# Value products in the third shared PSUM bank, a reordered setup, and a new slot table, in a fused attention and stencil kernel

### What does this kernel compute?

```python
emb = silu(sin_emb(timestep)) @ W_ada + b_ada
scale, shift = split(emb[:, None, :], 2)
x = ln(src) * (1 + scale) + shift
q, k, v = heads(x @ Wq + bq), heads(x @ Wk + bk), heads(x @ Wv + bv)
scores = where(src_mask, -inf, q @ k.T / 4 + attention_bias)
x = x + merge(softmax(scores) @ v) @ Wo + bo
h = ln(x) * g2 + beta2
x = x + gelu2(h @ W1 + b1) @ W2 + b2        # gelu2(a) = a * sigmoid(1.702 a)

Af, Bf = A_grid * x, B_grid * x             # 2 and 3 products with fixed grids
df = -(grad(Af[0], rows) + grad(Af[1], columns)) + 0.5 * (grad2(Bf[0], rows)
      + grad2(Bf[1], columns) + 2 * grad(grad(Bf[2])))
out = maximum(x + df * dt, 0)
```

### Which lines change?

The value products write M2 in place of M0 from the second item on, at slot 10 in place of 8. The stencil matrices and grids are loaded in the second item, and their setup goes there too: the edge coefficients stay on VectorE, the full-grid ones go to GpSimd. The bias that is folded through W1 is computed at the end of TensorE's prologue, in place of after slot 5 of the first item. The split of the second half of the first item's queries and keys goes to a buffer of its own. The slots of all engines are given anew. Cut to its core:

```diff
-AT_SP = {"src": 23, "mask": 7, "scatter": [10, 31], "bias": [11, 24, 6, 7], "store": 20}
-AT_POOL = {"power1": 0, "mask": 18, "power2": 15, "x2b": 28, "one_plus_tanh": [20, 24, 26, 27],
-           "g low": [25, 27, 30, 30], "u low": 12, "products": 11, "u1": 12, "u2": 5, "sides": 18, "side_sum": 18,
-           "centre_sum": 20}
-AT_PE = {"x.T": 13, "qk": [18, 28], "v": 8, "rec.T": 3, "rec spread": 6, "wo": 11, "h.T": 16,
-         "ffn1": [18, 19, 22, 26], "ffn2": [28, 33, 33, 35], "stencil": 14}
-AT_ACT = {"x.T": 12, "qk": [15, 28], "rec.T": 0, "rec spread": 5, "h.T": 13, "x": 1, "h": 13,
-          "tanh": [17, 19, 22, 25], "gelu high": [20, 22, 25, 28], "relu": 25}
-AT_DVE = {"norm1": 1, "x split": 13, "qk split": [19, 30], "v": 7, "rec": 0, "context": 6, "x2": 12, "h split": 15,
-          "gelu": [21, 23, 24, 26], "u high": 10, "edges": 5, "edge sums": 8, "z": 25, "x3": 35}
+AT_SP = {"src": 20, "mask": 5, "scatter": [11, 30], "bias": [11, 20, 6, 7], "store": 18}
+AT_POOL = {"power1": 1, "mask": 14, "power2": 15, "x2b": 31, "one_plus_tanh": [21, 24, 26, 27],
+           "g low": [25, 27, 30, 30], "u low": 14, "products": 4, "u1": 9, "u2": 7, "sides": 18, "side_sum": 19,
+           "centre_sum": 23}
+AT_PE = {"x.T": 13, "qk": [18, 28], "v": 10, "rec.T": 3, "rec spread": 6, "wo": 11, "h.T": 17,
+         "ffn1": [18, 20, 22, 26], "ffn2": [28, 33, 33, 35], "stencil": 14}
+AT_ACT = {"x.T": 13, "qk": [15, 27], "rec.T": 0, "rec spread": 6, "h.T": 14, "x": 2, "h": 13,
+          "tanh": [17, 19, 22, 25], "gelu high": [20, 23, 27, 28], "relu": 23}
+AT_DVE = {"norm1": 1, "x split": 14, "qk split": [19, 31], "v": 10, "rec": 0, "context": 9, "x2": 13, "h split": 15,
+          "gelu": [20, 22, 24, 26], "u high": 10, "edges": 5, "edge sums": 8, "z": 23, "x3": 35}
...
-        sten_raw = (x2, x2b)
+        sten_raw = (u1, u2)
...
+        qk_first = xT[:, 1]
+
+        def scattered(c, i):
+
+            return (i + 1) * (16 * 4 * PARTS)
+
...
                 load_weight(4)
+                sp.wait_ge(s_xn, 2)
+                load_src(1)
                 sp.wait_ge(s_zero, 3)
                 sp.wait_ge(s_qhl, 1)
                 scatter(sp, 0, (0,))
                 sp.wait_ge(s_cur, 1)
                 load_bias(0, 1)
-                sp.wait_ge(s_xn, 2)
-                load_src(1)
                 load_weight(3)
                 sp.wait_ge(s_qhl, 2)
-                scatter(sp, 1, (0, 1))
+                scatter(sp, 1, (0, 1), from_=qk_first)
...
-                            if i == 0:
-                                (load_w2, load_grids)[gr - 2]()
+                            if i == 0 and gr == 2:
+                                load_w2()
+                            if i == 1 and gr == 2:
+                                sp.wait_ge(s_w2, len(w2_raw))
+                                load_grids()
...
+            def grid_coefficients(h):
+
+                def link(ins):
+                    ins.then_inc(s_grid, 1)
+
+                if h == 16:
+                    pool.wait_ge(s_edge, 1)
+                    link(pool.tensor_scalar(gA0, gA0, -2.0, 1.0, ALU.mult, ALU.mult))
+                    link(pool.tensor_tensor(gL, gC, gR, ALU.add))
+                if h == 17:
+                    pool.wait_ge(s_grid, 2)
+                    link(pool.tensor_tensor(gR, gC, gR, ALU.subtract))
+                    link(pool.tensor_scalar(gL, gL, 0.5, 1.0, ALU.mult, ALU.mult))
+                if h == 19:
+                    pool.wait_ge(s_grid, 4)
+                    link(pool.tensor_scalar(gR, gR, 0.5, 1.0, ALU.mult, ALU.mult))
+                    link(pool.tensor_scalar(gC, gC, -1.0, 1.0, ALU.mult, ALU.mult))
+                    pool.wait_ge(s_grid, 6)
...
                 qk_product(0, 0, 1, M0)
+                folded_bias()
 
             def folded_bias():
+                pe.wait_ge(s_cur, 1)
                 pe.wait_ge(ld_w[4], 16)
                 pe.wait_ge(ld_c, 16 * 8)
                 for f in range(NF):
...
                     if att and h == AT_PE["v"]:
+                        Mv = M0 if zero else M2
                         if zero:
                             pe.wait_ge(s_split, 3)
-                        pe.wait_ge(s_qkf, (i + 1) * 4)
+                            pe.wait_ge(s_qkf, (i + 1) * 4)
+                        if i >= 2:
+                            pe.wait_ge(s_x3, i - 1)
                         for t in range(NT):
                             for k in range(NC):
-                                last = split_mm(M0[:, t, :], [xT[:, par, a, k, t * P:(t + 1) * P] for a in (0, 1)],
+                                last = split_mm(Mv[:, t, :], [xT[:, par, a, k, t * P:(t + 1) * P] for a in (0, 1)],
...
                     if post and h == AT_PE["wo"]:
-                        if att:
-                            pe.wait_ge(s_vev, i + 1)
+                        pe.wait_ge(s_vev, 1)
+                        pe.wait_ge(s_qkf, (i + 1) * 4)
...
                                 pe.wait_ge(s_w2, len(w2_raw))
+                                pe.wait_ge(s_vev, 2)
...
                     if sten and h == AT_PE["stencil"]:
+                        pe.wait_ge(s_vev, i + 1)
                         pe.wait_ge(s_ulo, (i - 1) * 2)
...
+            def stencil_setup(h):
+
+                if h == 25:
+                    act.wait_ge(ld_g, 16 * 7)
+                if h in (25, 27):
+                    act.activation(sten_w[:, (h - 25) // 2], sten_raw[(h - 25) // 2][:], ACT.Copy)
...
                 dve.wait_ge(s_xTf, (i + 1) * 2)
+                if i == 1:
+                    dve.wait_ge(scat[1], scattered(1, 0))
...
                 dve.wait_ge(s_qkf, i * 4 + 2 * c + 2)
-                if c == 1:
-                    dve.wait_ge(scat[0], (i + 1) * (16 * 4 * PARTS))
-                elif not (i == 0):
-                    dve.wait_ge(scat[1], i * (16 * 4 * PARTS))
-                dve.tensor_copy(qk[:, 0], qkf[:]).then_inc(s_qhi, 1)
+                into = qk_first if i == 0 and c == 1 else qk
+                if c == 1 and not (i == 0):
+                    dve.wait_ge(scat[0], scattered(0, i))
+                elif c == 0 and not (i == 0):
+                    dve.wait_ge(scat[1], scattered(1, i - 1))
+                    if i == 1:
+                        dve.wait_ge(scat[0], scattered(0, 0))
+                dve.tensor_copy(into[:, 0], qkf[:]).then_inc(s_qhi, 1)
                 dve.wait_ge(s_qhi, i * 2 + c + 1)
-                dve.tensor_tensor(qk[:, 1], qkf[:], qk[:, 0].bitcast(F32), ALU.subtract).then_inc(s_qhl, 1)
+                dve.tensor_tensor(into[:, 1], qkf[:], into[:, 0].bitcast(F32), ALU.subtract).then_inc(s_qhl, 1)
...
-            def grid_coefficients():
-                link(dve.tensor_scalar(gA0, gA0, -2.0, None, ALU.mult))
-                link(dve.tensor_tensor(gL, gC, gR, ALU.add))
-                link(dve.tensor_tensor(gR, gC, gR, ALU.subtract))
-                link(dve.tensor_scalar(gL, gL, 0.5, None, ALU.mult))
-                link(dve.tensor_scalar(gR, gR, 0.5, None, ALU.mult))
-                link(dve.tensor_scalar(gC, gC, -1.0, None, ALU.mult))
...
+            def grid_setup(h):
+
+                if h == 12:
                     dve.wait_ge(ld_g, 16 * 7)
-                if h in (26, 27):
-                    edge_coefficients(h - 26)
-                if h == 28:
-                    grid_coefficients()
+                if h in (12, 13, 14, 15):
+                    edge_coefficients((h - 12) // 2, h % 2)
+                if h == 15:
+                    dve.sem_inc(s_edge, 1)
...
-                                    M0[:, t, :].rearrange("p (h e d) -> p h e d", e=2, d=HD)[:, :, e, :],
+                                    Mv[:, t, :].rearrange("p (h e d) -> p h e d", e=2, d=HD)[:, :, e, :],
```

More of the change, by code:

```diff
@@ L198, in build @@
         s_v = sem("s_v"); s_vev = sem("s_vev")
-        s_pad = sem("s_pad"); s_mneg = sem("s_mneg")
+        s_edge = sem("s_edge"); s_grid = sem("s_grid"); s_pad = sem("s_pad"); s_mneg = sem("s_mneg")
         s_u2h = sem("s_u2h"); s_u2l = sem("s_u2l"); s_u1l = sem("s_u1l")
@@ L227, in run, with scatter @@
             tail(2 * (B // 2) - 1)
-        def scatter(eng, c, halves):
+        qk_first = xT[:, 1]
+        def scattered(c, i):
+            return (i + 1) * (16 * 4 * PARTS)
+        def scatter(eng, c, halves, from_=qk):
             for s in halves:
@@ L235, in scatter @@
                         into = Qs[rows, 4 * c:4 * c + 4, :] if w == 0 else Ks[rows, 8 * c + s:8 * c + 8:2, :]
-                        eng.dma_start(into.bitcast(F32), qk[64 * s:64 * s + 64, high_low[r], w, :].bitcast(F32))\
+                        eng.dma_start(into.bitcast(F32), from_[64 * s:64 * s + 64, high_low[r], w, :].bitcast(F32))\
                            .then_inc(scat[c], 16)
@@ L432, in body @@
                                            w2_hl[:, 0, 2 * q:2 * q + 2].bitcast(F32), ALU.subtract).then_inc(s_w2, 1)
+                    if i == 1:
```

(25 more changed lines are left out.)

### Where does the old version spend its time?

How to read it: one execution, slowest core, us unless ns; L and a number is a source line. 1 busy time by engine, 2 the same in 40 slices (tenths; PEclk the granted TensorE clock), 3 DMA queues, 4 the chain that set the end, 5 groups by cost and what they waited for, 6 DMA issues and landing times.

```text
span 1385.8 us, 34682 instructions
## 1 busy us (share of the span) xinstructions
PE 1315.1 (95%) x11184; PEld 1165.7 (84%) x11184; DVE 1089.7 (79%) x3799; ACT 1087.3 (78%) x3250; POOL 856.8 (62%) x981
## 2 busy tenths in 40 slices
PE   3879999999999999999999999999999999999986
PEld 3768888888888888888888888888888888888875
DVE  5578778888877778887888887788888778888758
ACT  2768888877888877888887788888778888778863
POOL 1206667666666766666776666676666667666653
PEclk8889999999999999999999999999999999999997
DMA  7765554465555456555446565545656554555510
GB/s 189 185 150 160 166 161 141 142 167 150 185 153 166 139 144 169 157 176 151 145 140 167 151 182 154 169 131 153 168 153 186 151 157 128 164 165 163 164 51 16
DMA packets 231108, 211.69 MB, mean 153 GB/s; under 512 B 29552, under 2 KB 230416, under 8 KB 230928
## 3 DMA queue, kind: packets, MB, share of 16 engines
q1 hardware_dynamic: 230448, 209.08, 52.9%
q10 hardware_dynamic: 480, 0.39, 0.2%
HBM read 150.68 MB, written 8.39 MB: 115 GB/s over the span
## 4 chain that ended last, share of the span: by engine, by line
PE 38%; DVE 22%; POOL 17%; issue 12%; ACT 9%; DMA 1%; ACTq 0%; SPq 0%; POOLq 0%; DVEq 0%
PE M L523 20%; POOL g_hl L453 8%; PE pT L566 6%; DVE bias L1165 6%; PE pS L554 3%; POOL x2b L446 3%; PE pS L556 3%; ACT Pb L898 3%; POOL th L450 3%; PE pCtx L584 2%; DVE qk L1040 2%; ACT th L939 2%; POOL rs L402 2%; DVE th L1227 2%; ACT xn L817 2%
## 5 line engine op out<-in xcount | busy, mean ns | idle before, releaser
L898 ACT ACTIVATE Pb<-bias,nmax 128x256 f32<-128x256 f32 x1024 | 510.8, 503 | 116.6 <-DVE nmax L1165 116.0
L1165 DVE CUSTOM_DVE_ANT_0 bias<-pS,bias 128x256 f32<-128x256 f32 x1024 | 389.7, 418 | 84.4 <-PE pS L556 76.8
L566 PE MATMUL pT<-ident,Pb 128*128 128x128 f32 x2048 | 309.9, 274 | 8.7 <-ACT PT L870 4.0
L556 PE MATMUL pS<-Ks,Qs 128*128 128x256 f32 x1024 | 304.1, 379 | 0.0
L566 PEld LDWEIGHTS pT<-ident,Pb 128*128 128x128 f32 x2048 | 237.4, 141 | 11.3 <-ACT Pb L898 6.1
L556 PEld LDWEIGHTS pS<-Ks,Qs 128*128 128x128 f32 x1024 | 198.8, 194 | 17.5
L554 PE MATMUL pS<-mneg,ident_b 128*128 128x512 bf16 x512 | 197.9, 387 | 9.8 <-DMA Ks<-qk 7.8
L870 ACT ACTIVATE PT<-pT 128x512 f32<-128x512 f32 x352 | 205.5, 584 | 0.0
L523 PE MATMUL M<-w_hl,g_hl 128*128 128x256 f32 x1488 | 195.5, 283 | 10.4 <-POOL g_hl L453 10.4
L523 PE MATMUL M<-hT,w_hl 128*128 128x256 f32 x1512 | 201.5, 283 | 2.5 <-DVE hT L1330 1.9
L898 ACT ACTIVATION_READ_ACCUMULATOR Pb<-bias,nmax 128x1 f32 x1024 | 196.2, 192 | 0.0
(11 more groups left out here) (222 smaller groups left out, 2362.6 us busy)
## 6 DMA issues: line engine op xcount, KB each, us to landing
bias<-fside SPq DMA_DIRECT2D x256, 512.0 KB, 4.9
Qs<-qk SPq DMA_DIRECT2D x381, 64.0 KB, 2.8
Ks<-qk SPq DMA_DIRECT2D x381, 64.0 KB, 2.8
src<-x SPq DMA_DIRECT2D x32, 256.0 KB, 5.4
out<-u SPq DMA_DIRECT2D x31, 256.0 KB, 5.2
mask_w<-mask SPq DMA_DIRECT2D x32, 64.0 KB, 4.6
PT<-W SPq DMA_DIRECT2D x1, 1024.0 KB, 8.9
grids<-B_grid SPq DMA_DIRECT2D x3, 256.0 KB, 5.8
```

What stands on the lines that cost most here:

```text
L556: last = mm(pS[n % 2][:, t, :], Qs[:, hd // 2, t * P:(t + 1) * P], Ks[:, hd, :], start=False, stop=(t == NT - 1))
L566: last = nc.tensor.transpose(pT[n % 2][:, k, t * P:(t + 1) * P], Pb[:, n % P_RING, t, k * P:(k + 1) * P], ident[:])
L898: act.activation(Pb[:, n % P_RING, t], bias[:, n // GROUP % 2, n % GROUP, t], ACT.Exp, scale=-1.0, bias=nmax[:, n, t:t + 1], accum_out=sum ...
L1165: dve.tensor_tensor_reduce(out=bias[:, n // GROUP % 2, n % GROUP, t], in0=pS[n % 2][:, t], in1=bias[:, n // GROUP % 2, n % GROUP, t], scal ...
```

### How fast was the old version?

| | before |
|---|---|
| time, median of 3 | 1386.85 us |
| the profiled execution | 1387.62 us, span 1385.8 us |
| TensorE (PE) busy | 1315.1 us, 95% |
| VectorE (DVE) busy | 1089.7 us, 79% |
| ScalarE (ACT) busy | 1087.3 us, 78% |
| GpSimd (POOL) busy | 856.8 us, 62% |
| TensorE busy between 400 and 900 us | 492.41 of 500 us |
| mean granted TensorE clock | 0.984 |

### What was predicted before the run?

The prediction took TensorE to bound the kernel, idle only where it waits. Full pipeline 10, folded bias 4, stencil setup 3 and clock 1 sum to 18 us, so 1369 us, taken as 1371 us, between 1360 and 1386 us.

### Did it help?

Run time stayed within half a per cent, up by 0.25%.

The kernel after takes 1390.22 us (median of 20 runs, 1388.06 to 1393.3), the kernel before 1386.93 us in the same rounds (20 runs). The ratio is 1.0025, 95% interval 1.0014 to 1.0035: slower by a quarter of a per cent.

The account below looks back on a forecast made before the run.

Parts of the forecast that it names:

- 10 us from the full pipeline: TensorE between 120 and 1300 us: up to 16.6 us of two waits can go, 10 us counted because of small new waits.
- 8 us from the start: Start of the kernel: 4 us from the folded bias, 3 us from the stencil setup, 1 us from less idling.
- the forecast's sign: Whole kernel: faster, given a chance of 0.82, against 0.08 for the same and 0.10 for slower.
- The transposes of the normalised block, one slot later, lose their wait: TensorE, full pipeline: behind a group of 0.6 us, longer than the longest wait of 0.4 us; 6.9 us of waits could go.
- GpSimd's x2b sum stood ahead of the two last low halves of the feed-forward's input, so moving it ends TensorE's wait for them: Full pipeline, feed-forward's second layer: moving the 1.45 us sum to slot 31, behind both low halves, could remove 9.7 us of waits.
- A new slot table makes small waits elsewhere: Full pipeline: new small waits reduce the 16.6 us that could go to the 10 us counted.
- The folded bias moves into the idle ahead of the first scores: TensorE at the start: 6.83 us of work moves into 7.79 us of idle; 4 us counted, depending on W1 and narrow matmuls.
- Half of the gain from moving the stencil setup is kept, 3 us: First and second items: moving the setup later gains in the first; half is given back in the second, leaving 3 us.
- Less idling returns about 1 us of clock: TensorE between 70 and 84 us: slow matmuls, 0.99 us a pair against 0.59, recover about 1 us.
- The rival named in the forecast: Output projection at slot 11 waits 0.8 us in each of 31 items, adding 25 us: about 1399 us; slower given 0.10.

### Why was the prediction wrong?

The forecast was 1371 us (1360 to 1386), faster: 10 us from the full pipeline and 8 us from the start, against a kernel before of 1387 us. Measured was 1390.2 us, slower by 0.25%. Beside the sum of 18 us that the forecast rests on, the full pipeline fell short by 13.8 us and the start by 5.6 us, and the end lost 1.9 us.

**The main cause.** The new slot table puts TensorE's value products two slots later (10 in place of 8), and with them their evacuation (10 in place of 7) and the product of context and reciprocals (9 in place of 6) on VectorE and the copy of the spread reciprocals on ScalarE (6 in place of 5). Where the value products stood they covered 2.11 us of VectorE's products for the edges of the stencil; now TensorE waits there for the maxima of the scores, which come behind those products, and loses 0.39 us in every item of the full pipeline, and in two items 1.3 us more for the context product. With these four slots alone put back, bank and setup kept new, an item took 40.47 us in place of 40.86, and the kernel took 1377.55 us, 0.9941 of the kernel before: 11.7 us better, relative to it, than the whole change, and the forecast's sign. The four went together: with three, without ScalarE's copy, the kernel took 1.0135 of the kernel before. What each of them gives by itself was not measured; that the value products are what matters for the 0.39 us is read from the timelines, where VectorE is busy without a gap up to the late maxima and only the cover on TensorE is gone.

**"The transposes of the normalised block, one slot later, lose their wait": right.** From the scores ahead of them to the scores behind, that stretch fell from 1.78 to 1.54 us, 0.24 us per item, 7 us over the pipeline. What failed is the rest of the 10 us.

**"GpSimd's x2b sum stood ahead of the two last low halves of the feed-forward's input, so moving it ends TensorE's wait for them": wrong.** The wait stayed (9.7 us before, 10.3 us after, between 120 and 1300 us). GpSimd in the kernel before shows why, in rows that I had seen:

```profile
646.21 1.28 POOL L453 TENSOR_TENSOR g_hl<-th,g_hl 128x512 fp32r<-128x512 f32 x1
648.55 1.27 POOL L453 TENSOR_TENSOR g_hl<-th,g_hl 128x512 fp32r<-128x512 f32 x1 [1.05 <-ACT g_hl L945]
```

Behind x2b GpSimd was idle 1.05 us for ScalarE's high half before the last low half, and the last one is what TensorE needs. x2b stood in a gap. After the change both last low halves wait for ScalarE, 2.08 and 0.20 us in the item near 810 us.

**"A new slot table makes small waits elsewhere" was a term of 6.6 us (16.6 us that could go, 10 counted); it measured twice that.** Over 28 items, 28 times 0.39 us and twice 1.3 us are 13.5 us. I took it from no row: the slot that the value products left was named, and what they had covered wasn't looked for. What went (7 us for the transposes, and 0.12 us an item between the scores on either side of the stencil's matmuls, 3 us) was outweighed: these 28 items together took 3.8 us more, where 10 us less were forecast.

**The folded bias moves into the idle ahead of the first scores: right, and counted too small.** I counted 4 of 6.83 us since W1 might land late. The matmuls began at 23.46 us, 0.26 us behind the work ahead of them, and took 3.85 us at a granted clock of 0.96 (6.83 us at 0.50 before); the fourth scores came 6.8 us earlier, the whole 6.83 us.

**"Half of the gain from moving the stencil setup is kept, 3 us": wrong.** The other half, the cost in the second item, was an estimate of about 3 us without a row. The first item gained 6.3 us where the setup had stood, and the second lost 11.9. The wait of 4.45 us that VectorE had for the stencil's loads in the first item became 6.39 us in the second, ahead of the projection's bias and the norm, on which TensorE's next transposes hang: TensorE stopped 10.43 us and came back at the lower clock (granted 0.58 from 92 to 100 us). From TensorE's transposes of the reciprocals in the first item to those in the second it took 53.4 in place of 41.5 us, and of 14.3 us gained 2.4 were left. With the edge operations five slots later and GpSimd's grid operations behind them the stop split into 1.81 and 5.82 us (1.0015 of the kernel before); with both moved into freer slots of the second and third items the kernel came level with the one before (1.0002), the value products still late. So this is the second cause, 3 us or so of it recovered; that the whole 11.9 us could be kept wasn't shown.

**"Less idling returns about 1 us of clock": not kept.** The stretch that I named, 70 to 84 us, had a granted clock of 0.64 before and 0.95 after, but the new stop brought 0.57 and 0.58 from 84 to 100 us. That TensorE ran at 0.61 from 34 to 50 us in the kernel before, and at 1.00 after, was in no term and is part of the 14.3 us; how much wasn't shown.

**The end**, from TensorE's transposes of the reciprocals in the next-to-last item on, took 1.9 us more and was in no term. With all slots as in the kernel before the same stretch took 80.0 us (79.5 before, 81.4 after), and 80.6 us with the four slots put back, so most of it belongs to the slots; the rest wasn't traced to one.

**The rival named in the forecast**, the projection waiting for the context product by 0.8 us in each item, came in two items, 1.1 us each. In one of them VectorE had first waited 1.19 us for a load of the attention bias. It comes and goes: with the value products late, one trace has it in no item, one in one and two in two; with the four slots put back it is in none.

### What carries over to other kernels?

Before a piece of work is moved on the busiest engine, ask what it covers where it stands: which other engine is behind there, and who needs its result two steps on. Move a piece together with what feeds it on the other engines, or one side waits for the other. A one-time setup put into a running pipeline stands in every engine's list; its wait for a load must come where nothing urgent is behind it on any of them.

### What did the runs show of the hardware that I had not expected?

A wait row for TensorE can understate its cost. Idle of 0.22 us cost 0.39 us per item by the length of an item and by the starts of the matmuls, since the transposes before it are drawn 0.60 us long but let the next group start after 0.43 us. The Trainium skill, "Perfetto Trace Analysis", section "Identifying the Most-Contended Engine", says that matmul busy time is no good measure of how close a kernel is to its limit, because pipelined matmuls look smaller in the trace, and to use the achieved share of peak operations and the busy share of weight loads. The trace agrees as to weight loads; the same 1180 us, from 120 to 1300 us, first after, then with four slots put back (TensorE, then weight loads):

```profile
120.00:1300.00 1180.00, 1161.31 (x10031) 1027.31 (x10030) 959.79 (x3342) 957.16 (x2914) 819.41 (x894) 1.00 0.54 156
```

```profile
120.00:1300.00 1180.00, 1169.08 (x10151) 1040.07 (x10149) 960.75 (x3377) 969.14 (x2942) 827.27 (x901) 1.00 0.55 158
```

Matmul busy time rises by 0.7%, weight loads by 1.2%, and so does the number of matmuls; the item is shorter by 1.0%.

With the setup spread over the second and third items, a VectorE operation on two elements a partition took 1.19 us in place of 0.17 us where GpSimd was at work: it started at 104.58 us and ended at 105.77 us, and GpSimd's operation ran from 104.47 to 105.75 us. The Trainium skill, "SBUF — State Buffer", section "Who interferes with whom", says that VectorE and GpSimd share one pair of ports; a VectorE instruction takes it in the modes that use two ports, which `tensor_scalar` can enter, and then whichever engine issues first has the pair for the whole instruction and the other is blocked. These rows agree, as the operation that came second ended with GpSimd's; that it ran in such a mode isn't shown. So a chain of small linked operations is dear wherever GpSimd is busy, and the gap that I chose for it on VectorE wasn't one on GpSimd.

Up to TensorE's transposes of the reciprocals in the first item, the profiles of the kernel after and of kernels whose edits touch later items alone differ by 3 us (66.9 to 69.9 us). The granted clock in the first 82 us was 0.94 in the kernel after and 0.88 with the setup spread, and the kernel with the setup spread has score pairs of 0.99 us at 40.64 and 44.91 us, where the kernel after has 0.59. So the 14.3 us gained in the first item are known from one profile each to some 3 us only.
